# A fused Mamba block: GpSimd waits in each slot for an operation of VectorE before its own two operations

**Profile.** The page is one execution under the profiler, slowest core; times in us unless marked ns, Lnnn a source line. Parts: engine busy times, 40 slices in busy tenths (PEclk is TensorE's granted clock), DMA queues, the critical chain, the costliest instruction groups (busy, mean ns, idle before and its releaser), DMA issues. The chain is left out here.

```text
span 6108.9 us, 77528 instructions
## 1 busy us (share of the span) xinstructions
PE 5679.6 (93%) x16088; PEld 2669.5 (44%) x16152; DVE 5716.6 (94%) x7057; ACT 3741.5 (61%) x4618; POOL 2723.2 (45%) x2139
## 2 busy tenths in 40 slices
PE   5999999999999999999999999999999999999998
PEld 2444444444444444444444444444444444444443
DVE  4999999999999999999999999999999999999997
ACT  3666666666666666666666666666666666666664
POOL 2544444444444444444444444444444444444443
PEclk9999999999999999999999999999999999999998
DMA  1122121121121211211212112112121121121120
GB/s 65 12 17 19 14 17 16 16 17 15 14 19 13 17 17 15 17 16 14 19 13 17 18 14 17 15 14 19 13 17 18 14 17 16 14 19 15 15 17 12
DMA packets 157893, 104.23 MB, mean 17 GB/s; under 512 B 121008, under 2 KB 121008, under 8 KB 157488
## 3 DMA queue, kind: packets, MB, share of 16 engines
q1 hardware_dynamic: 157488, 100.71, 18.2%
HBM read 42.63 MB, written 16.78 MB: 10 GB/s over the span
## 5 line engine op out<-in xcount | busy, mean ns | idle before, releaser
L1024 PE MATMUL state<-sources,tri_upto 128*128 128x512 f32 x4096 | 2024.1, 618 | 313.5 <-DVE term L1356 313.3
L715 ACT ACTIVATE decay<-cum,neg_a 128x1024 f32<-128x1024 f32 x1024 | 1137.3, 1111 | 1832.1 <-PE cum L1014 1827.7
L486 POOL TENSOR_SCALAR room<-total,limit 128x1024 f32<-128x1024 f32 x1024 | 1392.6, 1360 | 1434.8 <-ACT cum L731 1314.5
L475 POOL TENSOR_SCALAR step<-delta,limit 128x1024 f32<-128x1024 f32 x1024 | 1182.6, 1155 | 1822.2 <-PE cum L1014 1312.1
L1014 PE MATMUL cum<-step,tri_before 128*128 128x512 f32 x4096 | 1956.5, 600 | 3.5 <-DVE sources L1343 3.5
L1356 DVE SCALAR_TENSOR_TENSOR term<-state,crow,decay 128x1024 f32<-128x1024 f32 x1024 | 1309.8, 1279 | 218.0 <-PE state L1024 101.8
L1366 DVE TENSOR_TENSOR acc<-acc,term 128x1024 f32<-128x1024 f32 x1024 | 1499.3, 1464 | 0.2
L1343 DVE SCALAR_TENSOR_TENSOR sources<-cum,brow,dx 128x1024 f32<-128x1024 f32 x1024 | 1303.7, 1273 | 11.6 <-ACT cum L731 11.6
L1024 PEld LDWEIGHTS state<-sources,tri_upto 128*128 128x128 f32 x4096 | 745.8, 192 | 1217.5 <-issue 1141.9
L731 ACT ACTIVATE cum<-room,pos_a 128x1024 f32<-128x1024 f32 x1024 | 1143.5, 1117 | 159.4 <-POOL room L486 146.5
L1014 PEld LDWEIGHTS cum<-step,tri_before 128*128 128x128 f32 x4096 | 794.5, 195 | 999.4 <-issue 993.0
(11 more groups left out here) (127 smaller groups left out, 3653.2 us busy)
## 6 DMA issues: line engine op xcount, KB each, us to landing
hfirst<-hrows SPq DMA_DIRECT2D x496, 64.0 KB, 3.9
xt<-in_x SPq DMA_DIRECT2D x64, 256.0 KB, 2.7
hrows<-term SPq DMA_DIRECT2D x1024, 4.0 KB, 1.7
xres<-in_x SPq DMA_DIRECT2D x64, 256.0 KB, 2.7
out_x<-xres SPq DMA_DIRECT2D x64, 256.0 KB, 2.1
gate_last<-gate SPq DMA_DIRECT2D x512, 0.5 KB, 2.1
win<-in_w_in SPq DMA_DIRECT2D x2, 2048.0 KB, 10.7
hrows<-hrows SPq DMA_DIRECT2D x64, 64.0 KB, 2.3
```

The costliest lines, as they stand in the source:

```text
L475: nc.gpsimd.tensor_scalar(step[s % 2][:, :], delta[t.parity][:, :], limit[:, s:s + 1], 0.0, ALU.min, ALU.max).then_inc(step_ready, 1)
L486: nc.gpsimd.tensor_scalar(room[:, :], total[:, :], limit[:, s:s + 1], 0.0, ALU.min, ALU.max).then_inc(limited, 1)
L715: nc.scalar.activation(decay[s % 4][:, :], cum[s % 2][:, :], ACT.Exp, scale=neg_a[:, s:s + 1]).then_inc(decay_ready, 1)
L1024: last = nc.tensor.matmul(state[:, cols], tri_upto[:, :], source[s % 2][:, cols], start=True, stop=True)
```

**Old kernel.**

| quantity | value |
|---|---|
| time, median of 3 | 6098.78 us (6087.75 to 6100.33) |
| profiled execution, own time | 6110.88 us |
| profiled execution, span | 6108.9 us, 77528 instructions |
| PE (TensorE) busy | 5679.6 us, 93% |
| DVE (VectorE) busy | 5716.6 us, 94% |
| ACT (ScalarE) busy | 3741.5 us, 61% |
| POOL (GpSimd) busy | 2723.2 us, 45% |
| mean granted TensorE clock | 0.981 of full |

**Task.**

```python
A_bar = jnp.exp(d_c[..., None] * A)
BX = d_c[..., None] * B_c[:, :, None, :] * x_c[..., None]
log_A_cum = jnp.cumsum(jnp.log(jnp.maximum(A_bar, EPS)), axis=1)
A_cum = jnp.exp(jnp.minimum(log_A_cum, LOG_CLAMP))
A_cum_sh = jnp.concatenate([jnp.ones_like(A_cum[:, :1]), A_cum[:, :-1]], axis=1)
wcum = jnp.cumsum(BX / jnp.maximum(A_cum_sh, EPS), axis=1)
h_chunk = A_cum * wcum / jnp.maximum(A_bar, EPS) + h[:, None] * A_cum
y_c = jnp.einsum('bls,blds->bld', C_c, h_chunk) + D_param * x_c
...
x = x + attn(_layernorm(x), ...)
x = x + ffn_int8(_layernorm(x), ffn_rhs)
```

**Modification.** At the head of each of its 16 slots GpSimd now waits for a named operation of VectorE (`turn`): in most slots for the last one of VectorE's slot before that has two inputs in SBUF, by the counter which that operation raises. In the slots without such a counter (2 and 9, and a few at the two ends) it waits for `sources` of the same slot number, which VectorE issues in its slot before. After the wait GpSimd does `room` first and `step` second; before it was `step` first. No operation is added to or taken from any engine.

```diff
--- before.py
+++ after.py
@@ -81,6 +81,7 @@
 ROOM_POOL = (0, 1, 2, 3, 4, 5, 6, 7, 8, 9, 10, 11, 12, 13, 14, 15)
 
 
+AFTER_FRONT = {5: "tap1a", 6: "tap0b", 7: "halo_out", 10: "dt_lin", 11: "under", 12: "log1p", 13: "delta", 14: "dx"}
 EXP_AND_LN = "natural_log_exp_and_others"
 
 
@@ -527,17 +528,40 @@
                     if s in ROOM_POOL:
                         limit_sum(t, s)
 
+            def turn(t, s, more, more2):
+
+                prev, nxt = t.shift(-1), t.shift(1)
+                prev2 = prev.shift(-1) if prev is not None else None
+                if s == 0:
+                    if prev2 is not None:
+                        pool.wait_ge(end_dve, at(END_DVE, prev2, "inv"))
+                elif s == 1:
+                    pool.wait_ge(carry_in, t.n + 1)
+                elif s == 3 and prev2 is not None:
+                    pool.wait_ge(end_dve, at(END_DVE, prev2, "out"))
+                elif s == 4 and prev is not None:
+                    pool.wait_ge(end_dve, at(END_DVE, prev, "fixg"))
+                elif s == 8 and more2:
+                    pool.wait_ge(norm_dve, at(NORM_DVE, t.shift(2), "var_eps"))
+                elif s == 15 and prev is not None:
+                    pool.wait_ge(end_dve, at(END_DVE, prev, "rstd"))
+                elif s in AFTER_FRONT and more:
+                    pool.wait_ge(front_dve, at(FRONT_DVE, nxt, AFTER_FRONT[s]))
+                else:
+                    pool.wait_ge(source_ready, slot_at(t, s))
+
             def body(t, more, more2):
                 prev, nxt = t.shift(-1), t.shift(1)
                 for s in range(NS):
+                    turn(t, s, more, more2)
+                    if s + 2 < NS and s + 2 in ROOM_POOL:
+                        limit_sum(t, s + 2)
+                    if more and s + 2 >= NS and s + 2 - NS in ROOM_POOL:
+                        limit_sum(nxt, s + 2 - NS)
                     if s + 3 < NS:
                         limit_step(t, s + 3)
                     elif more:
                         limit_step(nxt, s + 3 - NS)
-                    if s + 2 < NS and s + 2 in ROOM_POOL:
-                        limit_sum(t, s + 2)
-                    if more and s + 2 >= NS and s + 2 - NS in ROOM_POOL:
-                        limit_sum(nxt, s + 2 - NS)
                     if s == 0 and prev is not None:
                         finish(prev)
                     if more:
```

**Outcome.** New time over old: 0.958, so faster.

The changed kernel takes 5839.97 us in the median (5838.48 to 5844.63, 4 runs) against 6099.52 us before (6087.75 to 6100.33): a ratio of 0.958, 95% interval 0.9563 to 0.9597. The profiled execution itself took 5838.48 us.

A forecast was written before the change was run, and what follows sets the result against it. TensorE and VectorE are both near their limit; with VectorE relieved, TensorE binds. 6099 - 313 us of waiting for `term` = 5786 us, remaining waits and collisions taken as even with a clock rise; predicted 5790 us, range 5680 to 5960.

The forecast's parts named there:

- TensorE's 313 us of waiting for `term`: In slots with many VectorE extras TensorE waits for `term`, 313 us in all; the time falls by about that.
- what would stay: Some waits in the fullest slots and collisions in slots 2 and 9 remain; taken as even with a clock rise.
- The clock: TensorE's granted clock, 0.981 before, may rise when its gaps close; taken as even with the waits and collisions left.
- 500 us of VectorE's time: Stretching of `acc` and the taps beside GpSimd costs VectorE about 500 us over the run; most should go.
- 260 in `acc`: VectorE's `acc`: (1464 - 1210) ns x 1024 = 260 us of stretching beside GpSimd.
- The tap term: VectorE's convolution taps: (433 - 272) ns x 1536 = 247 us of stretching beside GpSimd.
- slots 2 and 9: Collisions of GpSimd with VectorE will stay in these two slots; no size of their own given.
- a late `step`: `step` comes last; TensorE's `cum` waits 0.3 us in 1024 slots, half the saving lost: about 6250 us; slower 0.12.

**Why the prediction was right, and which of its steps were not.**

**The main cause is shown.** The kernel became 4.2% faster (6099.5 to 5840.0 us) because GpSimd's two 1.11 us operations of a slot no longer run beside VectorE's operations with two SBUF inputs, and VectorE then holds up TensorE much less in the slots where it set the pace (313 us of waiting before, 124 us after). With the two operations cut to 32 of 1024 columns and nothing else changed, the kernel took 5745.5 us and the sum `acc` fell from 1464 to 1213 ns: the gain comes with no wait at all once the overlaps are gone. How much of it is the overlaps' own price is not measured apart, as ScalarE also gets the short copies sooner. With the same kind of wait at another point, where `acc` starts, it took 6370.4 us, 4.4% longer than before: being paced by VectorE is no gain in itself. (About three quarters of that loss is one slot, where GpSimd's D_param product met `acc`.) With the new order alone it took 6184.0 us, 1.3% longer.

**What bounds the kernel: right, with one term mis-sized.** The prediction held that VectorE sets the pace in the slots with many extra operations, TensorE in the others, and that the time falls by about TensorE's 313 us of waiting for `term`, to 5790 us (range 5680 to 5960). The time was 5840 us. That wait fell by 190 us, not 313; TensorE's other idle time fell by 19 us and its busy time by 63 us, which makes the 272 us of the span. So the forecast was 50 us too low because it let the whole wait vanish, while 123.5 us stayed. It set what would stay against what the clock would give back, and called the two even: 123.5 us stayed, and 63 us of busy time and 19 us of other idle time came back, which leaves 41 us of the span. Most of what stayed does not come from these overlaps: with GpSimd's two operations cut to 32 columns TensorE still waited 94.1 us for `term`.

**The clock: foreseen as a possibility, and seen.** In the kernel before, the profile by windows has for one of TensorE's gaps, at the end of slot 6, and the 3.5 us after it (us; then busy us of PE, PEld, DVE, ACT, POOL, the granted clock, DMA share, GB/s):

```profile
3037.00:3039.00 2.00, 0.13 (x1) 0.00 (x0) 2.00 (x6) 1.98 (x2) 1.08 (x1) 1.00 0.00 0
3039.10:3042.60 3.50, 3.50 (x5) 1.44 (x6) 3.10 (x5) 3.21 (x3) 0.00 (x0) 0.52 0.59 95
```

TensorE did 0.13 us of work in 2.00 us, and then ran at 0.52 of full clock, near its lower level of 1.2 GHz: four `state` matmuls took 3.58 us, against 1.88 us elsewhere. With fewer such gaps the mean granted clock rose from 0.981 to 0.992, and TensorE's busy time times that clock is the same in both kernels (5571 and 5572 us), so the clock accounts for the 63 us. A gap of TensorE can thus be paid for a second time. Not each one is: after its gap of 1.03 us behind slot 4 of the same tile, four `state` matmuls took 1.96 us.

**What the overlaps cost VectorE: the total nearly right, its terms not all.** The prediction expected 500 us of VectorE's time, 260 in `acc` and 247 in the convolution taps, and most of it to come back; 365 us came back, and 478 us with the two operations of GpSimd cut to 32 columns. The tap term was mis-sized: it set a mean length of one tap, 433 ns, against a spacing of 2.18 us / 8 = 272 ns, but successive taps overlap in the records (an undisturbed one has a mean of 342 ns). Busy time against busy time gives 573.0 - 429.6 = 143 us. `acc` gave back 140 us, because a new collision took some away; with the two operations cut short it gave back 257 us (1499.3 to 1241.9), so that term was sized well. Two operations that the sum left out gave 90 us: a softplus step (122.0 to 82.2 us) and a normalised copy (84.2 to 34.7 us); the new order without the waits shortened these two as much (82.3 and 34.2 us).

**Where collisions stay: wrong.** The prediction named slots 2 and 9, where the wait is for `sources`. Slot 2 has none (`acc` 1.22 us), and slot 9 has one (1.58 us) that costs nothing, since TensorE sets that slot (5.59 us before and after). The one that counts is in slot 14. GpSimd's D_param product, 2.37 us, follows its two operations there, and the change pushes it onto `acc`, which takes 2.56 us for 1.22. The new order does this without any wait (2.57 us), and so do the waits with the old order (2.34 us). The slot went from 4.34 to 5.69 us. With that product cut to 32 columns the changed kernel took 5773.5 us, 67 us less, and the slot was back at 4.34 us. The step that failed: the prediction moved two operations and left out the third, which stands behind them in the same list. That a late `step` would hold up TensorE, its way to a slower kernel, did not happen: in the changed kernel no matmul waited for `step`, and TensorE's weight loads, which run beside its matmuls, waited 17.8 us in all, 0.9 us at most. With the two operations cut short the waits cost nothing (5742.0 us with waits and new order, 5745.5 us without).

**The order.** The prediction gave the order of GpSimd's two operations no share. With the waits it has one: with `step` first the kernel took 5899.3 us, 59 us more, since ScalarE then waits 392 us for `room` instead of 102. Without the waits the new order, `room` first, cost 1.3%: it put the D_param product onto `acc` (slot 14 took 7.46 us for 4.34), which outweighed the 1.7 us a tile that the other slots gained. So 199 us of the 260 come from the waits with the old order, and the rest only from both together.

The Trainium skill, page "SBUF — State Buffer", sections "Who interferes with whom" and "Summary: rules for kernel authors", states that a VectorE instruction with two SBUF inputs contends with a GpSimd instruction that reads SBUF, and that the later one to issue blocks until the first has finished. The traces agree: `acc`, which began 0.87 us after the D_param product, took 2.57 us for 1.22, and `room`, which began 0.36 us after `acc`, took 1.83 us for 1.11, while `term`, with one SBUF input, had 1.28 us with GpSimd beside it. The first of these sections of the Trainium skill also states that a `tensor_scalar` of VectorE can enter a two-port mode, in which it contends with GpSimd too. The traces fit that: the normalised copy, a `tensor_scalar` from SBUF, fell from 1316 to 542 ns once GpSimd no longer ran beside it.

What is not settled: about 31 us between the changed kernel with the short product (5773.5 us) and the one with short `room` and `step` (5742.0 us). Slot 8 has 4.30 us in the first and 3.98 us in the second. ScalarE waits 85.5 us for `room` in the first and 0.3 us in the second, which may be the reason; no run isolated it.

**What to carry to other kernels.**

Where VectorE and GpSimd both work from SBUF, look in the timeline at which VectorE operations have an input in PSUM, and put GpSimd's work under those; here `term` kept 1.28 us with GpSimd beside it. With the two operations of GpSimd cut to 32 columns a wait at the right point cost nothing (5742.0 us with waits and new order, 5745.5 us without), and one at the wrong point, at the start of `acc` instead of behind it and the extra operations, gave a kernel 4.4% slower than with no wait and the old order. Follow the whole list of the engine that is delayed or reordered: an operation that used to end just ahead of a collision is pushed into it, as the D_param product was, which alone cost 67 us here. Size such a term by busy time against busy time, not by a mean length against a spacing.

**What the hardware showed that was not expected.**

The collision does not always fall on VectorE. With GpSimd started at `acc`, `acc` kept 1.22 us, and `room`, `xcT` and `step` each waited in turn for the one before (1.83, 2.14 and 2.08 us for 1.11, 1.28 and 1.11): each time the operation that began second paid. What it pays does not go by its own size: with the new order alone, an operation of VectorE on a single column, which takes 0.21 us elsewhere, took 1.07 us behind `room`. One engine's mean length alone can hide a collision: with GpSimd started at `acc`, `acc` looked better (1297 ns) than in the changed one (1327 ns), while the time was 9% worse.
